# First attention: heads copied along the partitions, probabilities as the stationary operand, and products of zeros

## The chip, the cores and the metric

One Trainium2 chip, all 8 cores. Each core computes its own 2 of 16 sequences with the same program; nothing is exchanged. The metric is the time of one execution on the device in microseconds, that of the slowest core.

## What is computed

Two transformer layers over x (16 x 128 x 256) with a context (16 x 128 x 256). Each part adds to x:

```
x = x + cross_attention_0(layernorm(x), ctx, ctx)   # changed here
x = x + moe_0(layernorm(x))                         # 16 experts, 4 taken
x = x + attention_1(layernorm(x), ctx)              # self and cross, fp8 rounding
x = x + block_1(layernorm(x))                       # causal attention, then a MoE of 8 experts
```

The first attention has no projections. Queries are the normed x, keys and values both the context, and the heads are cut from the token axis: 8 heads of 16 rows, attention between the 256 channels:

```
qh = q.reshape(B, 8, 16, 256); kh = k.reshape(B, 8, 16, 256); vh = v.reshape(B, 8, 16, 256)
qk = einsum('bhdq,bhdl->bhql', qh, kh) / sqrt(16)
sm = softmax(qk, axis=-1)                            # 256 x 256 for each head
ret = einsum('bhql,bhdl->bhdq', sm, vh).reshape(B, 128, 256)
return gamma * ret
```

## The kernel before

The stages follow one another in one program: first attention (`layer0_attention`), MoE "b", second attention ("c"), causal attention ("d"), MoE "e". Each engine has its own instruction list; the order is written by hand with `ticks`, which calls each part of a step with a lag: (3, turn) runs the transposes of step u in tick u + 3. Semaphores connect the engines.

First attention: 16 steps, one for each head of each of the core's 2 sequences. In step u
- DVE (`query`, L354) subtracts the mean from x and multiplies by a column that holds -0.25/std in the rows of head h and zero elsewhere. So all 128 rows of x stay in place and the other heads' rows are zero.
- PE (`scores`, L430) multiplies in f32 with all 128 rows contracted. DVE takes the minimum (`minimum`, L359; the sign is turned), ACT the exponentials with their sums (`exps`, L404), DVE the reciprocals (L366), POOL multiplies the 128x512 probabilities by them (`scale`, L314).
- PE transposes the probabilities (`turn`, L440), ACT evacuates them (`evacuate`, L412), PE multiplies (`weighted`, L452): 32 columns of values (zero for the other head of a pair) are loaded as the stationary operand, and 256 columns of transposed probabilities move. After every fourth head DVE adds gamma times the result to 64 rows of x (`update`, L375).

`keep_clock` (L106) is a number of bf16 products of a tile of zeros, 128 x 128 by 512 columns, whose result nobody reads. Before: 9 ahead of the first attention, 8, 2 and 1 at the head of each MoE.

Weights: `Weights` streams 60 chunks through 16 slots. A chunk is loaded in its upper bf16 part (`load`, L196), negated (`negate_on_vector` L201 on DVE in the first attention, `negate` L210 on ACT after), and the f32 chunk is added to it by an accumulating DMA (`lower`, L219), which gives the lower part. Both are issued by POOL. At most 4 chunks are in flight (RING); `fetch(n)` issues the lower part of n and the upper part of n + 4. BEFORE = 7 chunks are negated by `negate_on_vector` during the first attention (and one at its end); in the MoE "b" each of 16 steps fetches one, except in the steps of PAUSES. From the second attention on, the tables LOADS, LOWERS and NEGATES say in which step each chunk is handled. `ContextHeads` (L871) projects the context in and after the last steps of the MoE "b" with the chunks of x_w (16 to 19).

## Time and profile before

| | |
|---|---|
| median of 3 runs (lowest to highest) | 400.61 us (400.33 to 402.68) |
| the profiled execution, its own time | 402.19 us |
| its span, slowest core (all cores) | 400.4 us (396.0 to 400.4) |
| PE busy | 356.9 us, 89% |
| DVE, ACT, POOL busy | 71%, 63%, 42% |
| first attention | up to 51.1 us |
| MoE "b" | 51.1 to about 126 us |

The profile is that of core 2. PE is TensorE's matmuls, PEld its weight loads, which overlap with matmuls. A time in a row counts from the span's start. Of a matmul the end is modelled, so durations of single matmuls overlap, and the spacing of starts is what they cost. An f32 product of the scores is recorded as two matmuls.

### The profile page before, as it was taken

To read this page: it belongs to the slowest core of one execution; us is meant where nothing else is said; L and a number is where in the kernel's file an instruction comes from. 1 tells how busy PE (TensorE), PEld (TensorE's weight loads), DVE (VectorE), ACT (ScalarE), POOL (GpSimd) and SP (SyncE) were. 2 spreads that over 40 slices of the span, in tenths; PEclk is the share of its full clock that TensorE was granted. 3 is DMA by queue.
4 is the path that set the end of the run, shared out by engine and by line. 5 is a ranking of instruction groups with operands and counts; after the bars stand their busy time and mean duration, and the time that the engine had idled before them with its cause. 6 is when DMAs were issued, how large, how long until landed. Compare 5 with 4: busy or idle time off the path is not lost.

```text
span 400.4 us, 7884 instructions; the slowest of 8 cores (396.0 to 400.4 us)
## 1 busy us (share of the span) xinstructions
PE 356.9 (89%) x2696; PEld 279.6 (70%) x2696; DVE 282.9 (71%) x862; ACT 250.3 (63%) x586; POOL 169.5 (42%) x230
## 2 busy tenths in 40 slices
PE   6899989999998758889999987876889879999996
PEld 3665558888884347778888876444666647888885
DVE  3699668899996666799999999563645546354444
ACT  2665537465556868999999984065867736654331
POOL 3878922232413244765665645264345431310000
PEclk8999989999999887999999999899899998999999
DMA  4999999999996889588586671829999957899000
GB/s 89 124 144 147 144 151 139 153 153 153 151 152 90 124 119 144 72 124 111 74 119 102 94 107 16 128 26 136 152 150 145 134 77 106 116 155 124 2 0 29
DMA packets 20952, 44.81 MB, mean 112 GB/s; under 512 B 4384, under 2 KB 5424, under 8 KB 20912
## 3 DMA queue, kind: packets, MB, share of 16 engines
q0 software_dynamic: 17280, 43.00, 76.6%
q1 hardware_dynamic: 3488, 1.05, 1.5%
q8 instruction: 22, 0.36, 0.4%
q10 hardware_dynamic: 144, 0.26, 0.2%
q14 instruction: 18, 0.15, 0.1%
HBM read 87.03 MB, written 0.26 MB: 218 GB/s over the span
## 4 chain that ended last, share of the span: by engine, by line
PE 33%; issue 21%; DVE 19%; POOL 17%; DMA 5%; ACT 3%; SPq 1%; POOLq 0%; DVEq 0%; ACTq 0%
PE ps L646 14%; PE ps L683 5%; POOL ca_rstd L1256 5%; POOL w_upper L196 4%; DVE ca_nq L1515 4%; POOL w_lower L219 4%; DMA w_upper<-in_e_w 3%; DVE ca_stats L1489 3%; PE ps L1323 2%; DVE ca_y L1554 2%; POOL a_prob L314 2%; PE ps L1382 2%; PE ps L452 2%; PE ps L430 2%; PE ps L1347 1%
## 5 line engine op out<-in xcount | busy, mean ns | idle before, releaser
L646 PE MATMUL ps<-m_XT,w_upper 128*128 128x256 bf16 x512 | 88.3, 278 | 0.2 <-DVE m_XT L737 0.2
L210 ACT ACTIVATE w_lower<-w_upper 128x1536 bf16<-128x1536 bf16 (+2 forms) x52 | 70.1, 1352 | 8.7 <-DMA w_upper<-in_e_w 8.7
L646 PE MATMUL ps<-m_XT,w_lower 128*128 128x256 bf16 x256 | 71.1, 278 | 0.0
L646 PEld LDWEIGHTS ps<-m_XT,w_upper 128*128 128x128 bf16 x512 | 50.9, 100 | 7.8 <-DVE m_XT L737 1.0
L683 PE MATMUL ps<-w_upper,m_hT 128*128 128x256 bf16 x256 | 43.6, 273 | 0.8 <-DVE x L832 0.6
L1323 PE MATMUL ps<-w_upper,ct_xs 128*128 128x256 bf16 (+1 forms) x256 | 36.5, 258 | 3.1 <-DVE ct_xs L1103 2.8
L683 PE MATMUL ps<-w_lower,m_hT 128*128 128x256 bf16 x128 | 34.9, 273 | 0.0
L606 ACT ACTIVATE m_hT<-m_hid 128x512 bf16<-128x512 f32 x32 | 20.0, 626 | 23.7 <-DVE m_hid L798 16.7
L1237 POOL TENSOR_TENSOR ca_prob<-ca_prob,ca_rsum 128x512 f32<-128x512 f32 x16 | 16.8, 1049 | 33.6 <-DVE ca_rsum L1547 33.6
L811 DVE TENSOR_TENSOR m_hT<-m_hid,m_hT 128x512 bf16<-128x512 f32 x32 | 22.0, 687 | 12.7 <-ACT m_hT L606 12.7
L219 POOL DMA_DIRECT2D w_lower<-in_e_w x16 | 14.2, 889 | 38.4 <-ACT w_lower L210 35.4
L1323 PE MATMUL ps<-w_lower,ct_xs 128*128 128x256 bf16 (+1 forms) x128 | 30.0, 258 | 0.0
L1446 ACT ACTIVATE ca_qk<-ps,cs_hw 128x256 f32<-128x256 f32 (+1 forms) x64 | 27.8, 538 | 3.0 <-PE ps L1336 3.0
L1323 PEld LDWEIGHTS ps<-w_upper,ct_xs 128*128 128x128 bf16 x256 | 23.9, 102 | 6.9 <-DVE ct_xs L1103 2.1
L683 PEld LDWEIGHTS ps<-w_upper,m_hT 128*128 128x128 bf16 x256 | 24.9, 98 | 4.6 <-DVE m_hT L811 1.6
L646 PEld LDWEIGHTS ps<-m_XT,w_lower 128*128 128x128 bf16 x256 | 25.5, 100 | 3.5
L219 POOL DMA_DIRECT2D w_lower<-in_b_w x16 | 14.2, 890 | 29.6 <-ACT w_lower L210 28.5
L806 DVE TENSOR_TENSOR m_hid<-ps,m_sig 128x512 f32<-128x512 f32 x16 | 11.1, 691 | 22.2 <-ACT m_sig L598 22.2
L1256 POOL TENSOR_TENSOR ca_rstd<-ca_var,half 128x6 f32<-128x6 f32 x16 | 22.0, 1377 | 10.7 <-DVE ca_var L1507 10.7
L1435 ACT ACTIVATE ca_prob<-ps,ca_nmax 128x128 f32<-128x128 f32 x64 | 22.8, 379 | 5.7 <-DVE ca_nmax L1540 5.7
L1264 POOL TENSOR_TENSOR da_nq<-da_ra,da_rb 128x512 f32<-128x512 f32 (+1 forms) x16 | 14.5, 968 | 23.2 <-DVE da_rb L1531 23.2
L598 ACT ACTIVATE m_sig<-ps 128x512 f32<-128x512 f32 x16 | 9.5, 596 | 23.4 <-PE ps L646 23.1
(230 smaller groups left out, 952.2 us busy)
## 6 DMA issues: line engine op xcount, KB each, us to landing
w_upper<-in_b_w POOLq DMA_DIRECT2D x16, 384.0 KB, 11.1
w_lower<-in_b_w POOLq DMA_DIRECT2D x16, 384.0 KB, 11.1
w_upper<-in_e_w POOLq DMA_DIRECT2D x16, 384.0 KB, 11.0
w_lower<-in_e_w POOLq DMA_DIRECT2D x16, 384.0 KB, 11.8
w_upper<-in_c_w POOLq DMA_DIRECT2D x16, 320.0 KB, 8.5
w_lower<-in_c_w POOLq DMA_DIRECT2D x16, 320.0 KB, 7.2
w_upper<-in_d_w POOLq DMA_DIRECT2D x4, 384.0 KB, 8.1
w_lower<-in_d_w POOLq DMA_DIRECT2D x4, 384.0 KB, 7.8
```

The lines of the kernel that those rows point to most:

```text
L196: pool.dma_start(self.parts[0][:, s, cols], self.chunks[n]).then_inc(self.upper_in[r], 16)
L210: act.activation(self.parts[1][:, s, cols], self.parts[0][:, s, cols], ACT.Copy, scale=-1.0).then_inc(self.negated, 1)
L219: pool.dma_start(self.parts[1][:, s, cols], self.chunks[n], accum_op=ALU.add).then_inc(self.lower_in[r], 16)
L606: act.activation(hT[:, s, 0].rearrange("p f t -> p (f t)"), hid[:, s, :], ACT.Copy).then_inc(h_hi, 1)
L646: mm = pe.matmul(GU[:, 2 * (u % 2) + half, blocks(f)], w.part(a, FIRST + u, at, at + P), XT[:, b, ch, :], start=(ch == 0 and (a, b) == PRO ...
L683: mm = pe.matmul(OUT[:, e % 2 * B + t, 0:D], hT[:, u % 2, b, f, t * P:(t + 1) * P], w.part(a, FIRST + u, at, at + D), start=(part == 0 and ...
L811: dve.tensor_tensor(hT[:, s, 1].rearrange("p f t -> p (f t)"), hid[:, s, :], hT[:, s, 0].rearrange("p f t -> p (f t)"), ALU.subtract).then ...
L1237: eng.tensor_tensor(prob[:, p], prob[:, p], rsum[:, p, :, None].to_broadcast([P, 4, P]), ALU.mult).then_inc(p_ok, 1)
L1256: pool.tensor_tensor(rstd[:, p, :], var[:, p, :], k.half[:, 0:NH], ALU.pow).then_inc(rstd_ok, 1)
L1323: mm = pe.matmul(QKV[:, bank, lo * P:hi * P], tokens(which, xpart, ch, b), weights, start=(ch == 0 and (wpart, xpart) == PRODUCTS[0]), sto ...
L1435: ins = act.activation(prob[:, p, h, :], S[:, h * P:(h + 1) * P], ACT.Exp, bias=nmax[:, p, h:h + 1], scale=-1.0, accum_out=sums[:, p, h:h ...
L1446: ins = act.activation(qk[:, p, a:b, :].rearrange("p h d -> p (h d)"), TQ[:, a // 4, a % 4 * P:(a % 4 + b - a) * P], ACT.Identity, bias=hw ...
```

## The change

In the first attention:
- The normed x and the context (times -1/4) are split into upper and lower bf16 parts. A constant matrix `pick` of zeros and ones, made on DVE, copies the 16 rows of a head into 4 row groups by bf16 products (`spread_pair`, for two heads at once): queries (upper, lower, upper, lower) and contexts (upper, upper, lower, lower), so that 64 contracted rows give all four products of parts. DVE copies the result out of PSUM as bf16 (`stacked`). The scores are then two bf16 products of 64 rows.
- The exponentials no longer sum. The transposed probabilities are the stationary operand of `weighted` and 17 columns move: 16 of values and one of ones, which gives the sums. POOL no longer scales; after the 8 heads of a sequence DVE divides (`divided`), PE transposes back (`turn_out`), and DVE adds gamma times it to all 128 rows of x (`update`).
- Lags of transposes and weighted sum are 2 and 3 instead of 3 and 4. The head mask is gone, gamma is loaded after x and context.
- Products of zeros: 12 instead of 9 at the start, 7 more between the two first spreads and 3 after, 2 in each of ticks 0 and 1, one ahead of the transposes of each step (two in the last two), 4 ahead of the last transposes back, and 10 instead of 8 at the head of each MoE.

In the weight stream BEFORE is 6 instead of 7, PAUSES are (2, 7, 12) instead of (4, 9, 14), and the second attention's tables are one chunk later at their start and the same at their end.

```diff
             for b in range(B):
                 sp.dma_start(self.x[:, b, :], io["x"][:, b, :]).then_inc(self.x_in[b], 16)
-                if b == 0:
-                    for n in names[:2]:
-                        sp.dma_start(self.small[n][:], io[n]).then_inc(self.first_in, 16)
                 sp.dma_start(self.ctxn[:, b, :], io["ctx"][:, b, :]).then_inc(self.ctx_in[b], 16)
-            for n in names[2:]:
+            sp.dma_start(self.small["gamma"][:], io["gamma"]).then_inc(self.first_in, 16)
+            for n in names[1:]:
                 if n == "b_db":
                     sp.wait_ge(self.db_zeroed, 1)
...
-    def keep_clock(self, pe, times):
+    def keep_clock(self, pe, times, bank=3):
         for _ in range(times):
-            pe.matmul(self.ps[:, 3, :], self.still[:, 0:P], self.still[:], start=True, stop=True)
+            pe.matmul(self.ps[:, bank, :], self.still[:, 0:P], self.still[:], start=True, stop=True)
...
-    BEFORE = 7
-    PAUSES = (4, 9, 14)
+    BEFORE = 6
+    PAUSES = (2, 7, 12)
     LOADS = {
-        "c": {**{u: [28 + u] for u in range(8)}, **{u: [27 + u] for u in range(9, 16)}},
+        "c": {u: [27 + u] for u in range(16)},
         "d": {-1: [43, 44], 0: [45, 46], 1: [47], 2: [48, 49], 3: [50], 4: [51], 5: [52], 6: [53], 7: [54]},
         "e": {-1: [55, 56], 0: [57], 1: [58], 2: [59]},
     }
     LOWERS = {
-        "c": {**{u: [24 + u] for u in range(12)}, 13: [36], 14: [37], 15: [38]},
+        "c": {u: [23 + u] for u in range(16)},
         "d": {-1: [39, 40], 0: [41, 42], 1: [43], 2: [44, 45], 3: [46], 4: [47], 5: [48], 6: [49], 7: [50]},
         "e": {-1: [51, 52], **{u: [53 + u] for u in range(7)}},
     }
     NEGATES = {
-        "c": {**{u: [25 + u] for u in range(11)}, 11: [36], 12: [37], 13: [38], 14: [39], 15: [40]},
+        "c": {0: [24], 1: [25, 26], **{u: [25 + u] for u in range(2, 16)}},
...
-    PAIR = 2 * DQ
-    SLOTS = 4
-    HALF = P // 2
+    GROUPS = H // 2
+    COPIES = 4
+    ROWS = COPIES * DQ
+    VC = DQ + 1
     STEPS = B * H
-    FIRST = [0] + [b * H - 6 for b in range(1, B)]
+    PAIRS = STEPS // 2
+    LOGITS, PROBS = 3, 4
+    SCALE = -float(DQ) ** -0.5
     sb = lambda n, s, dt=F32: k.sb(scope, f"a_{n}", s, dt)
     stats = sb("stats", [P, B, 6])
     mv = sb("mv", [P, B, 2])
     rstd = sb("rstd", [P, B])
-    gamma, hmask = k.small["gamma"], k.small["head_mask"]
-    rmask = sb("rmask", [P, H, B])
-    qm = sb("qm", [P, SLOTS, D])
-    vT = sb("vT", [P, DC, H, PAIR])
-    nmax = sb("nmax", [P, SLOTS, DC])
-    sums = sb("sums", [P, SLOTS, DC])
-    rsum = sb("rsum", [P, SLOTS, DC])
-    prob = sb("prob", [P, SLOTS, DC, D])
+    gamma = k.small["gamma"]
+    pick = sb("pick", [P, 2, 2, GROUPS * P], BF16)
+    xn = sb("xn", [P, B, D])
+    parts = sb("parts", [P, 2, 2, B, D], BF16)
+    stack = sb("stack", [P, 2, 2, D], BF16)
+    v = sb("v", [P, DC * B * H, VC])
+    nmax = sb("nmax", [P, LOGITS, DC])
+    prob = sb("prob", [P, PROBS, DC, D])
     probT = sb("probT", [P, 2, DC, D])
-    S, PT, R = ps[:, 0:4, :], ps[:, 4:6, :], ps[:, 6:8, :]
+    rsum = sb("rsum", [P, B, DC * H])
+    att = sb("att", [P, B, DC, P])
+    S, PT, R, RS = ps[:, 0:LOGITS, :], ps[:, 3:5, :], ps[:, 5:7, :], ps[:, 7, :]
+    weighed = lambda b: R[:, b, 0:DC * H * VC].rearrange("p (n c) -> p n c", c=VC)
...
+        pool.wait_ge(made, 3)
+        pool.tensor_copy(v[:, :, 0:DQ], k.ctxT[:].rearrange("p c b (h d) -> p (c b h) d", d=DQ)).then_inc(v_ok, 1)
+        root(1)
+        w.load(pool, 2)
+        w.load(pool, 3)
+        for n in range(w.BEFORE - 1):
+            w.fetch(pool, n)
+            if n == 1:
                 pool.wait_ge(k.ctx_hi, 1)
                 pool.tensor_tensor(k.ctx2[:, 1], k.ctxT[:], k.ctx2[:, 0], ALU.subtract).then_inc(k.ctx_lo, 1)
...
+        dve.memset(pick[:], 0.0).then_inc(picked, 1)
+        dve.wait_ge(picked, 1)
+        dve.wait_ge(k.consts, 1)
+        heads = ident[:].rearrange("p (h r) -> p h r", r=DQ)[:, :, None, :].to_broadcast([P, H, 2, DQ])
+        for part in range(2):
+            for kind, at in ((0, slice(part, COPIES, 2)), (1, slice(2 * part, 2 * part + 2))):
+                ins = dve.tensor_copy(pick[:, kind, part].rearrange("p (h s r) -> p h s r", s=COPIES, r=DQ)[:, :, at, :],
+                                      heads)
+        ins.then_inc(pick_ok, 1)
...
+        def context_lower(b):
+            dve.wait_ge(c_hi, b + 1)
+            dve.scalar_tensor_tensor(out=parts[:, 1, 1, b, :], in0=ctxn[:, b, :], scalar=SCALE,
+                                     in1=parts[:, 1, 0, b, :], op0=ALU.mult, op1=ALU.subtract).then_inc(c_lo, 1)
+        def query_upper(b):
+            dve.wait_ge(rstd_ok, b + 1)
+            dve.tensor_scalar(xn[:, b, :], x[:, b, :], mv[:, b, 0:1], rstd[:, b:b + 1],
+                              ALU.subtract, ALU.mult).then_inc(normed, 1)
+            dve.wait_ge(normed, b + 1)
+            dve.tensor_copy(parts[:, 0, 0, b, :], xn[:, b, :]).then_inc(x_hi, 1)
+        def query_lower(b):
+            dve.wait_ge(x_hi, b + 1)
+            dve.tensor_tensor(parts[:, 0, 1, b, :], xn[:, b, :], parts[:, 0, 0, b, :], ALU.subtract).then_inc(x_lo, 1)
+        def stacked(j):
+            dve.wait_ge(spread, j + 1)
+            if j >= 2:
+                dve.wait_ge(scores_ok, 2 * j - 2)
+            dve.tensor_copy(stack[:, j % 2].rearrange("p k t -> p (k t)"), RS).then_inc(stack_ok, 1)
...
+        def divided(b):
+            dve.wait_ge(pv_ok, H * (b + 1))
+            dve.reciprocal(rsum[:, b, :, None], weighed(b)[:, :, DQ:VC]).then_inc(recip_ok, 1)
+            dve.wait_ge(recip_ok, b + 1)
+            dve.tensor_tensor(att[:, b].rearrange("p c (h d) -> p (c h) d", d=DQ), weighed(b)[:, :, 0:DQ],
+                              rsum[:, b, :, None].to_broadcast([P, DC * H, DQ]), ALU.mult).then_inc(att_ok, 1)
+        def update(b):
+            dve.wait_ge(att_turned, b + 1)
+            dve.wait_ge(k.first_in, k.FIRST)
+            dve.scalar_tensor_tensor(out=x[:, b, :], in0=R[:, b, 0:D], scalar=gamma[:, 0:1], in1=x[:, b, :],
+                                     op0=ALU.mult, op1=ALU.add).then_inc(x_ok, 1)
+        measure(0)
+        context_lower(0)
+        query_upper(0)
+        query_lower(0)
+        stacked(0)
+        def pairs(u):
+            if u % 2 == 1 and u // 2 + 1 < PAIRS:
+                stacked(u // 2 + 1)
+        def others(u):
+            if u == 0:
+                measure(1)
+            elif u == 2:
+                query_upper(1)
+                query_lower(1)
+            elif u == 3:
+                context_lower(1)
+            elif u == STEPS // 2:
                 k.cross.make(dve)
+            elif u == H + 3:
+                divided(0)
+            elif u == H + 5:
+                update(0)
         def negate(u):
-            n = u // 2 - 1
+            n = u // 2 - 2
             if u % 2 == 0 and 0 <= n < w.BEFORE:
                 w.negate_on_vector(dve, n)
-            elif u == STEPS - 1:
-                w.negate_on_vector(dve, w.BEFORE)
-        ticks(STEPS, [(-1, measure), (-1, query), (0, minimum), (1, reciprocal), (1, cross_scales), (3, negate),
-                      (5, update)])
+        ticks(STEPS, [(0, pairs), (0, minimum), (0, others), (0, negate)])
+        w.negate_on_vector(dve, w.BEFORE)
+        divided(1)
+        update(1)
...
+        def exps(u):
+            s, t = u % LOGITS, u % PROBS
+            act.wait_ge(min_ok, u + 1)
+            if u >= PROBS:
+                act.wait_ge(turned, u - (PROBS - 1))
+            for c in range(DC):
+                ins = act.activation(prob[:, t, c, :], S[:, s, c * D:(c + 1) * D], ACT.Exp,
+                                     bias=nmax[:, s, c:c + 1], scale=-1.0)
+            ins.then_inc(exp_ok, 1)
...
-        ticks(STEPS, [(1, exps), (3, evacuate), (1, ctx_upper)])
+        context_upper(0)
+        ticks(STEPS, [(1, exps), (1, others), (2, evacuate)])
     @block.tensor
     def _(pe):
         pe.wait_ge(k.still_ok, 1)
-        k.keep_clock(pe, 9)
+        k.keep_clock(pe, 12)
         pe.wait_ge(k.consts, 1)
+        pe.wait_ge(pick_ok, 1)
+        def spread_pair(j):
+            b, g = j // GROUPS, j % GROUPS
+            if j:
+                pe.wait_ge(stack_ok, j)
+            for kind, ready in ((1, c_lo), (0, x_lo)):
+                if j == 0 and kind == 0:
+                    k.keep_clock(pe, 7)
+                pe.wait_ge(ready, b + 1)
+                for part in range(2):
+                    mm = pe.matmul(RS[:, kind * D:(kind + 1) * D], pick[:, kind, part, g * P:(g + 1) * P],
+                                   parts[:, kind, part, b, :], start=(part == 0), stop=(part == 1))
+            mm.then_inc(spread, 1)
+        def pairs(u):
+            if u % 2 == 0 and u // 2 + 1 < PAIRS:
+                spread_pair(u // 2 + 1)
+            if u < 2:
+                k.keep_clock(pe, 2)
         def scores(u):
-            h, b = u % H, u // H
-            if h == 0:
-                pe.wait_ge(ctx_in[b], 16)
-            pe.wait_ge(q_ok, u + 1)
-            if u >= SLOTS:
-                pe.wait_ge(exp_ok, u - (SLOTS - 1))
+            j, rows = u // 2, slice(u % 2 * ROWS, (u % 2 + 1) * ROWS)
+            pe.wait_ge(stack_ok, j + 1)
+            if u >= LOGITS:
+                pe.wait_ge(exp_ok, u - (LOGITS - 1))
             for c in range(DC):
-                mm = pe.matmul(S[:, u % SLOTS, c * D:(c + 1) * D], qm[:, u % SLOTS, c * P:(c + 1) * P],
-                               ctxn[:, b, :], start=True, stop=True)
+                mm = pe.matmul(S[:, u % LOGITS, c * D:(c + 1) * D], stack[rows, j % 2, 0, c * P:(c + 1) * P],
+                               stack[rows, j % 2, 1, :], start=True, stop=True)
             mm.then_inc(scores_ok, 1)
         def turn(u):
-            pe.wait_ge(prob_ok, u + 1)
+            pe.wait_ge(exp_ok, u + 1)
             if u >= 2:
                 pe.wait_ge(evac_ok, u - 1)
+            if u >= STEPS - 2:
+                k.keep_clock(pe, 2, 3 + u % 2)
+            else:
+                k.keep_clock(pe, 1, 3 + u % 2)
             for lc in range(DC):
                 for qc in range(DC):
                     mm = pe.transpose(PT[:, u % 2, lc * D + qc * P:lc * D + (qc + 1) * P],
-                                      prob[:, u % SLOTS, qc, lc * P:(lc + 1) * P], ident[:])
+                                      prob[:, u % PROBS, qc, lc * P:(lc + 1) * P], ident[:])
             mm.then_inc(turned, 1)
         def weighted(u):
-            h = u % H
+            h, b = u % H, u // H
             pe.wait_ge(evac_ok, u + 1)
-            pe.wait_ge(v_ok, u + 1)
-            if h % 4 == 0 and u >= H:
-                pe.wait_ge(x_ok, (u - 4) // 4)
-            rows = slice(h // 2 * PAIR, (h // 2 + 1) * PAIR)
-            for lc in range(DC):
-                mm = pe.matmul(R[rows, h // 4, 0:D], vT[:, lc, h, :], probT[:, u % 2, lc, :],
-                               start=(h % 2 == 0 and lc == 0), stop=(h % 2 == 1 and lc == DC - 1))
+            if u == 0:
+                pe.wait_ge(v_ok, 1)
+            for qc in range(DC):
+                for lc in range(DC):
+                    mm = pe.matmul(R[:, b, (qc * H + h) * VC:(qc * H + h + 1) * VC],
+                                   probT[:, u % 2, lc, qc * P:(qc + 1) * P], v[:, (lc * B + b) * H + h, :],
+                                   start=(lc == 0), stop=(lc == DC - 1))
             mm.then_inc(pv_ok, 1)
-        ticks(STEPS, [(0, scores), (3, turn), (4, weighted)])
-    return x_ok, 2 * B
+        def turn_out(b):
+            pe.wait_ge(att_ok, b + 1)
+            for c in range(DC):
+                mm = pe.transpose(R[:, b, c * P:(c + 1) * P], att[:, b, c, :], ident[:])
+            mm.then_inc(att_turned, 1)
+        def others(u):
+            if u == H + 4:
+                turn_out(0)
+        spread_pair(0)
+        k.keep_clock(pe, 3)
+        ticks(STEPS, [(0, scores), (0, others), (2, turn), (3, weighted), (0, pairs)])
+        k.keep_clock(pe, 4)
+        turn_out(1)
+    return x_ok, B
...
-        k.keep_clock(pe, 8)
+        k.keep_clock(pe, 10)
```

## Rows read from the trace of the kernel before

**Rows 1.** The page's slices, 40 of 10 us each: PE's busy tenths and granted clock.
```profile
PE   6899989999998758889999987876889879999996
PEclk8999989999999887999999999899899998999999
```
**Rows 2.** Timeline of PE, one step: start us, us, line, operation, out<-moving,stationary, count.
```profile
16.49 1.13 PE L430 MATMUL ps<-ctxn,a_qm 128*128 128x256 f32 x4
17.46 0.60 PE L440 MATMUL ps<-ident,a_prob 128*128 128x128 f32 x4
17.99 1.05 PE L452 MATMUL ps<-a_probT,a_vT 128*32 128x256 f32 x4
18.97 1.13 PE L430 MATMUL ps<-ctxn,a_qm 128*128 128x256 f32 x4
```
**Rows 3.** The chain that ended last, at the head: start us, us, what.
```profile
8.68 1.34 POOL w_upper L196 x2
...
12.49 1.08 POOL a_prob L314
13.62 0.66 PE ps L440 x4
```
**Rows 4.** Timeline of all engines at the head: first moments, root, minimum, exponential.
```profile
4.42 0.43 DVE L341 BATCH_NORM_STATS2 a_stats<-x 128x6 f32<-128x256 f32 x1 [3.28 <-DMA x<-in_x]
...
5.47 0.57 POOL L295 TENSOR_TENSOR a_rstd<-a_rstd,half 128x1 f32<-128x1 f32 x1
...
8.10 0.69 DVE L359 TENSOR_REDUCE a_nmax<-ps 128x2 f32<-128x512 f32 x1 [1.03 <-PE ps L430]
...
8.83 0.47 ACT L404 ACTIVATE a_prob<-ps,a_nmax 128x256 f32<-128x256 f32 x1 [6.37 <-DVE a_nmax L359]
```
**Rows 5.** Groups by line, 0 to 75 us: busy us, mean ns, idle before.
```profile
L314 POOL TENSOR_TENSOR a_prob<-a_prob,a_rsum 128x512 f32<-128x512 f32 x16 | 19.5, 1224 | 4.3 <-DVE a_rsum L366 4.3
L404 ACT ACTIVATE a_prob<-ps,a_nmax 128x256 f32<-128x256 f32 x32 | 14.8, 472 | 11.5 <-DVE a_nmax L359 11.5
L359 DVE TENSOR_REDUCE a_nmax<-ps 128x2 f32<-128x512 f32 x16 | 11.0, 688 | 6.0 <-PE ps L430 5.9
L412 ACT ACTIVATE a_probT<-ps 128x512 f32<-128x512 f32 x16 | 9.6, 597 | 9.9 <-PE ps L440 9.8
L201 DVE TENSOR_SCALAR w_lower<-w_upper 128x1536 bf16<-128x1536 bf16 x8 | 5.8, 720 | 0.3 <-DMA w_upper<-in_b_w 0.3
```
**Rows 6.** The chain at the start of the first MoE (columns as in rows 3).
```profile
56.31 4.09 PE ps L646 x24
60.62 2.62 PE ps L646 x24
```
**Rows 7.** Timeline of PE's weight loads (PEld) in the last MoE's router.
```profile
330.68 0.97 PEld L628 LDWEIGHTS ps<-s_e_rw,m_fT 128*128 128x128 f32 x8 [0.49 <-ACT m_fT L575]
```
**Rows 8.** Timeline of all engines at the end of the first attention.
```profile
48.01 0.66 PE L440 MATMUL ps<-ident,a_prob 128*128 128x128 f32 x4 [0.28 <-POOL a_prob L314]
...
50.55 0.49 DVE L375 SCALAR_TENSOR_TENSOR x<-ps,s_gamma,x 64x256 f32<-64x256 f32 x1 [2.17 <-PE ps L452]
51.14 0.43 DVE L711 BATCH_NORM_STATS2 b_stats<-x 128x6 f32<-128x256 f32 x1
```
**Rows 9.** Stretches: length, busy PE, PEld, DVE, ACT, POOL, clock, DMA share, GB/s.
```profile
52.30:55.50 3.20, 2.03 (x14) 1.41 (x13) 2.27 (x10) 1.50 (x4) 2.67 (x7) 1.00 1.02 155
55.60:59.00 3.40, 3.39 (x16) 2.09 (x16) 2.79 (x17) 1.72 (x3) 0.00 (x0) 0.50 1.02 136
294.50:298.00 3.50, 1.80 (x16) 1.35 (x14) 1.62 (x4) 3.12 (x14) 0.00 (x0) 1.00 1.02 137
```
**Rows 10.** Timelines of POOL and PE, and landings of w_lower from 60 to 140 us.
```profile
112.78 0.87 POOL L219 DMA_DIRECT2D w_lower<-in_x_w  x1 [2.50 <-ACT w_lower L210]
...
131.81 0.59 PE L871 MATMUL ps<-w_upper,ctx 128*128 128x512 bf16 x2
...
DMA to landing us min/median/max: 6.0/9.5/14.2
```

More of the change, by code:

```diff
@@ L282, in _, with root @@
         pool.memset(ident[:], 0.0).then_inc(made, 1)
-        pool.memset(vT[:], 0.0).then_inc(made, 1)
-        pool.wait_ge(made, 3)
+        pool.wait_ge(made, 2)
         pool.affine_select(out=ident[:], in_=ident[:], compare_op=ALU.not_equal, fill=1.0, base=0,
                            pattern=[[-1, P]], channel_multiplier=1).then_inc(k.consts, 1)
-        def root(u):
-            if u not in FIRST:
-                return
-            b = FIRST.index(u)
+        pool.memset(v[:], 1.0).then_inc(made, 1)
+        def root(b):
             pool.wait_ge(moments, 2 * b + 2)
@@ L360, in minimum @@
                               AX.X, ALU.min).then_inc(min_ok, 1)
-        def reciprocal(u):
-            dve.wait_ge(exp_ok, u + 1)
-            if u >= SLOTS:
-                dve.wait_ge(prob_ok, u - (SLOTS - 1))
-            dve.reciprocal(rsum[:, u % SLOTS, :], sums[:, u % SLOTS, :]).then_inc(recip_ok, 1)
-        def update(u):
-            h, b = u % H, u // H
-            if h % 4 != 3:
-                return
-            dve.wait_ge(pv_ok, u + 1)
-            n = h // 4
-            rows = slice(n * HALF, (n + 1) * HALF)
-            dve.scalar_tensor_tensor(out=x[rows, b, :], in0=R[rows, n, 0:D], scalar=gamma[rows, 0:1],
-                                     in1=x[rows, b, :], op0=ALU.mult, op1=ALU.add).then_inc(x_ok, 1)
@@ L395, in ctx_upper @@
+        def others(u):
+            if u == 0:
+                context_upper(1)
+            elif u == 1:
                 act.wait_ge(k.ctxT_in, 16)
                 act.activation(k.ctx2[:, 0], k.ctxT[:], ACT.Copy).then_inc(k.ctx_hi, 1)
-        def exps(u):
-            s = u % SLOTS
-            act.wait_ge(min_ok, u + 1)
-            if u >= SLOTS:
-                act.wait_ge(turned, u - (SLOTS - 1))
-            for c in range(DC):
-                ins = act.activation(prob[:, s, c, :], S[:, s, c * D:(c + 1) * D], ACT.Exp,
-                                     bias=nmax[:, s, c:c + 1], scale=-1.0, accum_out=sums[:, s, c:c + 1])
-            ins.then_inc(exp_ok, 1)
@@ L1631, in laid_out @@
     io["ctxT"] = a["ctx_2048"].reshape(B, P, DC, P).transpose(3, 2, 0, 1)
-    io["head_mask"] = np.where(np.arange(P)[:, None] // 16 == np.arange(8)[None, :], -0.25, 0.0).astype(np.float32)
     io["gamma"] = full(a["L0_xattn_gamma"])
```

61 lines of the change are left out of this document (13 added, 48 removed).

## The prediction

> **What bounds the kernel now.** I read the page's activity slices first [rows 1]: TensorE (PE) is nearly always busy, its granted clock is full almost everywhere, with dips at the head, near 56 us and near 150 us. The first attention ends when DVE writes the last part of x; the next stage's first statistic starts at 51.14 us [rows 8]. So the question is what sets 51.14, and whether the work behind it follows if it comes earlier.
>
> The order of PE in a middle step [rows 2] answers the first part. Scores start at 16.49, transposes at 17.46, the weighted sum at 17.99, the next scores at 18.97: 0.97 + 0.53 + 0.98 = 2.48 us a step, without a hole. The other engines have less: on ACT two exponentials and one evacuation, on DVE a minimum and the masked query, on POOL the scaling of the probabilities, of 1.22 us on average [rows 5]. The chain [rows 3] shows that POOL sets the beginning (the first scaling only at 12.49, behind four weight loads and copies of values) and PE the middle. From the first transpose (13.62) to the end of the last one (48.01 + 0.66 = 48.67) it takes 35.0 us [rows 3, 8], against 15 x 2.48 + 0.66 = 37.9 if every step were full; the last steps have no scores.
>
> The second part: the weight stream. The DMA for the last context chunk's lower part is issued at 112.78, such a transfer lands 9.5 us later in the median and 14.2 at most, and its first product runs at 131.81 [rows 10]: a margin of 5 to 10 us. The MoE between is back to back on PE (24 products of 256 columns in 2.62 us [rows 6], or 0.109 us each). So an earlier start should pass through.
>
> **Price of PE's new step.** A step now has:
> - Scores: 2 bf16 products of 256 columns, 2 x 0.109 = 0.22 us [rows 6], instead of 0.97 [rows 2].
> - Spreading heads into copies: 4 such products for a pair of steps, 0.22 a step.
> - One product of zeros with 512 columns, 0.22 (twice 0.109).
> - 4 f32 transposes as before: 0.53 [rows 2], with the gap to the next block in it.
> - Weighted sum: the probabilities are now what is loaded, and 17 columns move. That is 4 f32 products, each two records, 8 in all. The nearest rows are the router's products, 128x128 f32 loaded and 8 columns moved: their 8 loads take 0.97 us, the last about 0.19 long, so (0.97 - 0.19)/7 = 0.11 each [rows 7]. Eight cost 0.89. Cutting the moved columns from 256 to 17 makes each record cheaper, 0.11 instead of 0.22, but there are twice as many, so nothing is won here.
> - Gaps between blocks. Four 256-column f32 records are 4 x 0.216 = 0.86, the chain's figure being of that size, but the block takes 0.97 [rows 2], so 0.1 stays open where the next block's load isn't hidden. I charge 0.10 for the weighted block and 0.03 for the bf16 ones, which show no gap in the MoE [rows 6]; bounds are 0 and 0.1 for every block.
>
> From the step in which transpose 1 runs to the end of transpose 15 there are 13 scores x 0.25, 17 zero products x 0.216, 15 transposes x 0.535, 14 weighted sums x 0.99 and 5 spreads x 0.47: 3.25 + 3.67 + 8.03 + 13.86 + 2.35 = 31.2 us. Without any gaps it is 27.6; with f32 loads of 0.14 us instead of 0.11 it is 33 or so.
>
> **Do the others keep up?** ACT: two exponentials and an evacuation, about 2 x 0.45 + 0.60 = 1.5 us a step [rows 5], less since no sums are read out. DVE: a minimum 0.69, half a stack copy (bounded by that minimum, which also reads 512 columns of PSUM) 0.35, half a negation of 0.72 [rows 5] 0.36: 1.4 us, with 1.6 us of small products of scales once in the middle. Both are below the 2.2 us of PE. Each score has two steps until its transpose and needs about 0.69 + 0.9 + 0.3. POOL loses its 16 scalings (19.5 us [rows 5]) and keeps the DMA issues and one subtraction. These removals cost and win nothing in the middle, where PE is last; they win at the head.
>
> **Head.** Moments start at 4.42 and the root is done at 5.47 + 0.57 = 6.04 [rows 4]; masks for choosing heads are built before (about 2.5 us of DVE from 0.9 on; hidden before x lands, and 1 us late at most if not). DVE then has context lower part 0.45, normalising 0.4, rounding 0.3, lower part 0.4: 7.6. On PE seven products of zeros stand between the two spreads: 6.6 to 8.2 at full clock. Spread, stack copy (0.7) and first scores take until 9.5, so the first minimum starts about 9.6, where it was 8.10 [rows 4]. 1.5 us are lost. But then no step waits for POOL: exponentials end at 11.1, stack 1 is ready at 11.6 behind the statistics of image 1, transpose 0 runs near 12.2, and the step of transpose 1 begins at 13.05. Uncertain by 0.7 either way; at half clock the twelve and seven products of zeros cost up to 1.5 more.
>
> **Tail.** The last transpose ends at 13.05 + 31.2 = 44.25. Evacuation 0.6 and PE's two weighted sums (2 x 0.99, the first beside the evacuation) lead to 46.3. Then new serial work: reciprocal 0.2, division 0.45, two transposes 0.45, the update 0.49 [rows 8], five hand-overs of 0.05 to 0.1: 48.2. Before it was 51.14 - 48.67 = 2.5 us from the last transpose, now it is 3.95. Four zero products (0.87) lie beside the division, and if it were faster they would be in front. Ten instead of eight at the head of the MoE cost 0.43, hidden in PE's wait for the norm.
>
> Gain at the MoE's start: 51.14 - 48.2 = 2.9 us. With the bounds of the step's price 6.5 down to 1.1, less the head's uncertainty.
>
> **The stream.** One chunk fewer is prefetched (6 for 7) and the three pauses are two steps sooner, so in the MoE a chunk is asked for 1 or 2 steps of 3.93 us later. Followed chunk by chunk with 10 us to landing, the tightest are the context chunks, about 3 to 4 us early, after 2.9 us of gain. The second attention has one more negation at its start, on ACT, beside DVE's work, and ends with the same chunk loaded, so what follows has the same distances as before. I charge nothing; uncovered, one late chunk costs its share of the stream, about 5 us at 0.77 MB. Gamma and the dropped head mask are off the path.
>
> **Sum.** The profiled execution took 402.19 us with a span of 400.4; the median of runs is 400.61. The gain doesn't depend on which one is taken: 400.6 - 2.9 = 397.7.
>
> **The clock.** It decides the rival below. Before 55.6 the profile has 3.2 us with PE busy 2.03 at full clock, with little streaming in it, and then 3.4 us at 0.50 [rows 9], 1.2 instead of 2.4 GHz; the first 24 products of the MoE took 4.09 instead of 2.62, a loss of 1.5 [rows 6]. A new step has 0.66 us of bf16 streams, 0.53 of transposes and 0.99 of loads in 2.2. The stretch from 294.5 to 298.0 is busy for 1.80 of 3.50 us, nine transposes and seven products of 256 columns, at clock 1.00 [rows 9], and this is thinner than a new step. The Trainium skill (TensorE: Matmul & The Clock Gate, Part 4: PE-mode transpose) says that transposes do not count as busy for the clock in the same way; by that rule a new step counts for a third of its time, and the fall to half clock becomes the rival "clock". The stretch at 294.5 speaks against it, as its transposes are half of its work and the clock stayed.
>
> **Rivals.**
> - Cheap blocks: no gaps between blocks and PE never waits. 27.6 instead of 31.2 us: 394.1. For it: the MoE has no gaps [rows 6]. Against it: 2.48 a step shows them with f32 [rows 2].
> - No net change: loads at 0.14 us, a head at half clock, or a late chunk of the stream take back the 2.9 us: 400.6. For it: the margin of 5 to 10 us [rows 10] shrinks. Against it: the rows' loads of 0.11.
> - Clock (slower): the 17-column products leave the array so idle that the clock falls in every other stretch of the attention. At alternating full and half clock the 31.2 us of PE work take 31.2/0.75 = 41.6, 10.4 more: 397.7 + 10.4 = 408. It decides from about 14 us of half clock on (7 us lost, less 2.9, is 1%). Against it: the zero product in each step, and the stretch at 294.5.
>
> **Chances.** My forecast 0.50 (397.7, of its own 395.5 to 400); cheap blocks 0.20; no net change 0.18; clock 0.12. The range runs from the cheap blocks to a little above no change: 394.0 to 402.0. 1% is 4.0 us, about what a measurement tells from nothing. Faster by more than that (below 396.6): cheap blocks and a quarter of my case, 0.33. Slower by more: the clock, 0.10. Within: 0.57.
>
> **What would show it.** In the profile after: steps of 2.1 to 2.3 us on PE with 8 weighted records about 0.11 apart; the first minimum near 9.6; the MoE's first statistic near 48.2; no wait of ACT's negations or PE for weight transfers in the MoE; granted clock 1.00 from 12 to 47 us. Wrong would be steps set by DVE or ACT, a clock of 0.5 inside the attention, or a gain at 48 us that is gone by the second attention.

## The result, and the profile after

The changed kernel takes 413.6 us in the median of 4 runs (413.12 to 414.35), beside 400.47 us of the kernel before on the same chip: a ratio of 1.0365, 95% interval 1.0293 to 1.0436. I had forecast 397.7 us, with a range of 394.0 to 402.0. The profiled execution took 413.79 us. Ratios, here and below, leave out executions in which one die as a whole is slower than the other or that are over 1.5% above the fastest (of this kernel they keep 414.35, 413.12 and a fifth run of 416.17), so they can differ from what the medians give.

First the cores, each with its span and its mean granted clock:

```profile
core 3: 411.9 us, clock 0.930
core 4: 406.9 us, clock 0.941
core 5: 389.4 us, clock 0.978
core 6: 390.7 us, clock 0.969
```

The program, the chip and the execution are the same, yet two cores need 390 us, below my forecast, and six need 407 to 412 at a lower clock. In each of the four other executions four or five cores are slow, other ones each time. The kernel's time is that of its slowest core. The page's slices (of core 3, answering to [rows 1]) say where:

```profile
PE   8979999999999955889999997788599879999996
PEclk9995559999999987899999999999699998999999
```

The three digits of 5 are the new thing, inside the first attention, while PE's busy share stays at 9: it works without rest at half speed. PE's timeline on core 3 shows the beginning:

```profile
25.96 0.60 PE L485 MATMUL ps<-ident,a_prob 128*128 128x128 f32 x4
26.40 0.96 PE L496 MATMUL ps<-a_v,a_probT 128*128 128x17 f32 x8
30.22 0.60 PE L471 MATMUL ps<-a_stack 64*128 64x256 bf16 x2 [2.85 <-DVE a_stack L353]
...
31.16 1.06 PE L485 MATMUL ps<-ident,a_prob 128*128 128x128 f32 x4
32.01 1.73 PE L496 MATMUL ps<-a_v,a_probT 128*128 128x17 f32 x8
...
34.53 0.60 PE L471 MATMUL ps<-a_stack 64*128 64x256 bf16 x2
```

PE had a hole of 2.85 us, waiting for a stack copy of DVE (L353). Behind it each block takes nearly double: the four transposes 1.06 for 0.60, the eight records of the weighted sum 1.73 for 0.96. DVE's timeline shows why its copy was late:

```profile
23.52 0.69 DVE L357 TENSOR_REDUCE a_nmax<-ps 128x2 f32<-128x512 f32 x1 [0.91 <-PE ps L471]
28.29 0.20 DVE L1090 RECIPROCAL cs_inv<-s_c_in_scale 128x8 f32<-128x8 f32 x1 [4.08 <-DMA s_b_db<-in_b_db]
...
29.48 0.68 DVE L353 CAST a_stack<-ps 128x512 bf16<-128x512 f32 x1
```

L1090 is the first of the small products of scales for the cross attention, which stand in step 8. They wait for one semaphore that counts all small transfers; the last of these is b_db (16 KB), which the products don't read. Before, step 8 came at 28.3 us and b_db was there (issued at 11.9 to 12.9, it lands 10.9 to 13.7 us later over the eight cores, by 26.0 at the latest). Now step 8 comes at 24. The DMA view gives KB and us from issue to landing, of core 3 and of core 6:

```profile
s_b_db<-in_b_db SPq DMA_DIRECT2D x1, 16.0 KB, 16.6
```

```profile
s_b_db<-in_b_db SPq DMA_DIRECT2D x1, 16.0 KB, 8.2
```

On cores 5 and 6 it lands in 7.6 and 8.2 us and nothing waits; on the others it takes 15.7 to 19.0, and DVE waits 3.4 to 7.4 us. Those are the six slow cores. The stretches of cores 3 and 6 beside each other (columns as in rows 9):

```profile
20.00:30.00 10.00, 7.36 (x62) 5.91 (x60) 4.16 (x15) 4.58 (x10) 2.73 (x4) 0.98 1.06 154
30.00:40.00 10.00, 9.78 (x42) 7.32 (x43) 4.95 (x10) 3.49 (x8) 2.74 (x4) 0.50 1.00 139
...
60.00:70.00 10.00, 9.07 (x45) 5.41 (x45) 5.93 (x23) 1.61 (x5) 2.90 (x7) 0.81 0.17 14
```

```profile
20.00:30.00 10.00, 9.68 (x80) 7.80 (x82) 6.35 (x19) 6.34 (x15) 5.21 (x7) 1.00 1.06 156
30.00:40.00 10.00, 9.84 (x82) 8.34 (x82) 6.40 (x13) 6.62 (x15) 3.35 (x5) 1.00 1.07 166
```

From 30 to 40 us both PEs are busy all the time; one gets through 42 records, the other through 82. On core 3 the half clock lasts from 29.6 to 63.7 us, to the products of zeros that close the attention. The MoE's first statistic (L770) tells what the stage cost, first core 3, then core 6; it was 51.14 [rows 8]:

```profile
64.13 0.43 DVE L770 BATCH_NORM_STATS2 b_stats<-x 128x6 f32<-128x256 f32 x1
```

```profile
44.08 0.42 DVE L364 TENSOR_TENSOR a_att<-ps,a_rsum 128x256 f32<-128x256 f32 x1
44.56 0.44 PE L504 MATMUL ps<-ident,a_att 128*128 128x128 f32 x2
...
45.04 0.48 DVE L370 SCALAR_TENSOR_TENSOR x<-ps,s_gamma,x 128x256 f32<-128x256 f32 x1 [0.53 <-PE ps L504]
45.63 0.43 DVE L770 BATCH_NORM_STATS2 b_stats<-x 128x6 f32<-128x256 f32 x1
```

So core 3, with a wait of 4.1 us, starts the MoE 18.5 us later than core 6 without one. The two cores without a wait gain on themselves before: core 6 from 50.34 to 45.63, 4.7 us, and core 5 from 50.47 to 47.56, 2.9 us (it has half clock from 44.4 to 48.0). Two things have to be shown: that the wait is the cause, and why the clock doesn't come back.

### The profile page after: what moved, and what is told of

Its sections match the earlier page's. It is cut to its first block, busy times and chain, and to the rows that moved or that the text cites. A ratio compares the mean times of both kernels' runs of the same rounds, so it can differ in the third digit from the quotient of the medians.

```text
span 411.9 us, 8021 instructions; the slowest of 8 cores (389.4 to 411.9 us)
## 1 busy us (share of the span) xinstructions
PE 371.5 (90%) x2807; PEld 296.4 (72%) x2807; DVE 274.5 (67%) x850; ACT 249.1 (60%) x557; POOL 149.8 (36%) x199
## 4 chain that ended last, share of the span: by engine, by line
PE 40%; DVE 19%; issue 16%; POOL 11%; DMA 7%; ACT 3%; SPq 2%; DVEq 0%; POOLq 0%; ACTq 0%
PE ps L705 14%; PE ps L742 5%; POOL ca_rstd L1315 5%; DVE ca_nq L1574 4%; DMA s_b_db<-in_b_db 4%; PE ps L496 3%; PE ps L1382 3%; DVE ca_stats L1548 3%; POOL w_upper L194 3%; DMA w_upper<-in_e_w 3%; PE ps L1441 3%; POOL w_lower L217 2%; PE ps L1406 2%; DVE ca_y L1613 2%; SPq L87 2%
## 5 line engine op out<-in xcount | busy, mean ns | idle before, releaser
L705 PE MATMUL ps<-m_XT,w_upper 128*128 128x256 bf16 x512 | 87.1, 276 | 0.5 <-DVE m_XT L796 0.5
L208 ACT ACTIVATE w_lower<-w_upper 128x1536 bf16<-128x1536 bf16 (+2 forms) x53 | 71.4, 1356 | 5.9 <-DMA w_upper<-in_e_w 5.9
L742 PE MATMUL ps<-w_lower,m_hT 128*128 128x256 bf16 x128 | 34.9, 273 | 0.0
L104 PE MATMUL ps<-still 128*128 128x512 bf16 x91 | 30.2, 448 | 1.2 <-DVE still L99 1.2
```

Of the source, the lines that this page charges most:

```text
L104: pe.matmul(self.ps[:, bank, :], self.still[:, 0:P], self.still[:], start=True, stop=True)
L208: act.activation(self.parts[1][:, s, cols], self.parts[0][:, s, cols], ACT.Copy, scale=-1.0).then_inc(self.negated, 1)
L705: mm = pe.matmul(GU[:, 2 * (u % 2) + half, blocks(f)], w.part(a, FIRST + u, at, at + P), XT[:, b, ch, :], start=(ch == 0 and (a, b) == PRO ...
L742: mm = pe.matmul(OUT[:, e % 2 * B + t, 0:D], hT[:, u % 2, b, f, t * P:(t + 1) * P], w.part(a, FIRST + u, at, at + D), start=(part == 0 and ...
```

## Experiments

The theory: step 8's wait for b_db makes a hole in PE's work; the clock falls; and the new steps, busy but with little streaming (few columns moved in a given time), can't raise it again. The edits are against the changed kernel unless it is said otherwise. They ran in three groups, each on one chip and with its own runs of the kernel before: 399.67 us beside the products in step 14, the filled hole, the run without zero products and the early scales; 399.43 beside the own semaphore, the first run of two products, both ends and the pauses; 401.33 beside the rest.

**The products of scales in step 14** (this kernel is called scales_late below).

```
-            elif u == STEPS // 2:
+            elif u == STEPS - 2:
                 k.cross.make(dve)
```

> The changed kernel with one edit: the small products of the second attention's scales, which wait for all small transfers, are made in step 14 of the first attention instead of step 8. Theory A (the wait on DVE stops TensorE, the clock falls in that hole and the attention's own products cannot raise it again): no wait, no half clock inside the attention on any core, 389 to 391 us, like the two cores of the changed kernel whose small transfers had landed in time. Rival B (the new steps are too thin for the clock wherever they run, and the hole only chose the moment): the clock still falls on several cores between 15 and 45 us, over 400 us.

Measured: 395.06 us, ratio 0.9891 [0.9867, 0.9914]. All cores have spans of 390.9 to 393.2 us (expected were 389 to 391) and first statistics at 45.7 to 46.9, though b_db took 20.2 us on core 4. Core 3, whose 20 to 30 and 30 to 40 us answer to the rows above:

```profile
20.00:30.00 10.00, 10.00 (x82) 7.84 (x82) 5.64 (x10) 6.56 (x15) 5.00 (x7) 1.00 1.07 159
30.00:40.00 10.00, 10.00 (x82) 8.30 (x81) 7.44 (x21) 6.40 (x15) 3.46 (x5) 1.00 1.05 156
```

One line moved turns 3.7% slower into 1.1% faster. The wait at this place is the cause of the whole loss. This version is faster than both kernels, though by less than 2% than the one before.

**The scales' transfers on a semaphore of their own**, the products left in step 8.

```
+        self.scales_in, self.SCALES = self.sem("scales_in"), 16 * sum(n.startswith("c_") for n in names)
+        self.SMALL -= self.SCALES
...
-                sp.dma_start(...).then_inc(self.small_in, 16)
+                sp.dma_start(...).then_inc(self.scales_in if n.startswith("c_") else self.small_in, 16)
...
-        dve.wait_ge(k.small_in, k.SMALL)
+        dve.wait_ge(k.scales_in, k.SCALES)
```

> The changed kernel with the six small transfers of the scales (c_...) on a semaphore of their own, for which step 8's products of scales wait; all other small transfers are still waited for where the MoE begins. If step 8 waits only for the last small transfer, b_db, which these products don't read: no wait at 24 us, no half clock in the attention on any core, first MoE statistic near 46, and 394 to 396 us as with the products moved to step 14. Rival: the scales' own transfers, or DVE's own work at step 8, also hold it: then a wait of over 1 us stays at 24 to 28 us, the clock falls, and the time stays near 413.

Measured: 396.1 us, ratio 0.99 [0.987, 0.9931]. The products run at 23.6 to 24.5 us on every core without a wait, while b_db takes up to 20.8 us (core 4), and the first statistics are at 45.4 to 46.4. So it was the data of another stage that held them, not their own and not DVE's work.

**The hole filled with work:** 24 products of zeros in step 10, ahead of PE's wait for the stack.

```
-            pe.wait_ge(stack_ok, j + 1)
             if u >= LOGITS:
                 pe.wait_ge(exp_ok, u - (LOGITS - 1))
+            if u == 10:
+                k.keep_clock(pe, 24, u % LOGITS)
+            pe.wait_ge(stack_ok, j + 1)
```

> The changed kernel with the wait kept, and 24 products of zeros (24 x 0.216 = 5.2 us) on TensorE ahead of the scores of step 10, where it stops for the late stack. Theory A, in the form that the idleness of TensorE and not the wait itself costs the clock: the clock stays full in the attention on nearly all cores, the wait of 4 to 7 us remains as time, 392 to 397 us. Rival (the clock falls through something else, such as the DVE or the DMA traffic at that moment): half clock from about 29 us on as before, 411 us or more.

Measured: 401.33 us, ratio 1.0035 [1.0015, 1.0055]; 3 of 12 runs at 413 to 415. The time misses the 392 to 397 us that I expected: the 24 products take 5.3 us on every core, with or without a wait, and my expectation left that out. The profiled execution, one of the three, shows both outcomes. PE of core 7 and of core 3:

```profile
27.04 5.34 PE L104 MATMUL ps<-still 128*128 128x512 bf16 x24
32.31 0.39 PE L473 MATMUL ps<-a_stack 64*128 64x256 bf16 x2
```

```profile
26.79 5.34 PE L104 MATMUL ps<-still 128*128 128x512 bf16 x24
35.06 0.60 PE L473 MATMUL ps<-a_stack 64*128 64x256 bf16 x2 [2.93 <-DVE a_stack L353]
```

Core 7's DVE waited for b_db too (until 30.11), but PE had work over it: no fall behind it, and the first statistic at 51.94, beside 51.1 to 51.8 on the six cores without a wait. (Cores 7 and 2, with and without a wait, both have 3.4 us of half clock from 48.9 on.) On core 3 b_db came at 33.1, a hole of 2.93 us was left, and the clock was half from 34.9 to 69.0: span 413.3. The late transfer alone costs next to nothing; PE's idling costs.

**Without the zero product of each step**, with the scales in step 14.

```
-            else:
-                k.keep_clock(pe, 1, 3 + u % 2)
```

> Scales made in step 14, and the one product of zeros in each of steps 0 to 13 left out. If the product in each step is what holds the clock, it falls inside the attention and the time is over 400 us. If the step's own products suffice once there is no hole, 14 x 0.216 = 3.0 us are saved against the kernel with the late scales: 386 to 388 us.

Measured: 414.55 us, ratio 1.0344 [1.0293, 1.0395]. Core 3 (columns as in rows 9):

```profile
10.00:17.00 7.00, 6.76 (x49) 4.46 (x48) 6.65 (x14) 5.64 (x14) 2.03 (x4) 1.00 0.97 131
17.40:40.00 22.60, 22.60 (x103) 17.76 (x102) 8.45 (x14) 8.19 (x19) 6.70 (x9) 0.50 0.96 138
```

No long hole and no wait for b_db, and PE busy for 6.76 of 7.00 us, yet the clock falls at 17.2 us and stays at half until 68.4, on cores 3 and 4. Over the six executions it is two to five cores. The other six have spans of 389 to 392 and start the MoE 2.1 us sooner than with the zeros, counted from each core's first minimum. So these steps alone don't hold the clock safely, and the zero product, 0.22 us a step, buys that. That 2.1 us are gained where 14 products of 0.216 make 3.0 is below what I expected.

**The kernel before with its scales in step 5**, so that it waits as well.

```
-            if u == STEPS // 2:
+            if u == 5:
                 k.cross.make(dve)
```

> The kernel before with the same products of scales made in step 5 instead of step 8, so that DVE waits for the small transfers there too (about 4 to 7 us). Theory A with its second half (what is lacking in the new steps is the streaming that raises the clock again): the clock may fall for one stretch of 3.4 us, then the f32 products of 256 columns raise it again; 404 to 409 us. Rival (any such hole keeps the clock down for the rest of the attention, in either kernel): half clock until about 60 us, over 420 us.

Measured: 403.24 us, ratio 1.0118 [1.0076, 1.016]. That is a little less than the 404 to 409 expected. All eight cores wait 3.2 to 4.7 us; behind it two of them have one fall, of 3.4 us. Core 0:

```profile
26.20:29.40 3.20, 3.20 (x10) 1.43 (x8) 3.20 (x6) 2.33 (x9) 3.20 (x5) 0.50 0.66 78
29.60:40.00 10.40, 10.40 (x51) 6.57 (x52) 9.61 (x15) 6.25 (x20) 8.37 (x14) 1.00 0.98 130
```

The old steps, with eight f32 records of 256 columns each, have the clock back after 3.4 us. The wait costs 1.2% here and 4.8% in the new kernel (1.0365 over 0.9891). The holes that it leaves on PE aren't the same, though: 1.6 to 3.1 us here, 2.2 to 6.2 in the new kernel. And the old kernel falls less often: two of its four holes of 2.1 us and more (2.13 and 2.39, not 2.77 and 3.14) brought a fall, while all 18 such holes in the profiles of the new kernel and its variants did.

**Twenty products of zeros behind the hole:** step 10, after PE's wait for the stack. The edit is that of the filled hole, with 20 for 24 and behind the wait.

> The changed kernel, its wait in step 8 left as it is, with 20 products of zeros of 512 columns in step 10, directly after PE's wait for stack 5 and ahead of that step's scores. They cost 20 x 0.216 = 4.3 us at full clock, up to 8.6 at half. If the clock stays low only because the new steps stream too little to raise it: on cores with a hole the half-clock stretch ends within the burst, 4 to 9 us after it began, and the steps behind it then keep the full clock; such a core takes 390 + 4 of hole + 4.3 of burst + some 3 at half clock = 400 to 403, a core without a hole 394 to 395. Rival: what holds the clock down is not PE's own stream, or it falls back as soon as the steps return: a half-clock stretch up to the attention's end near 68, and 416 to 420.

Measured: 406.26 us, ratio 1.0119 [1.0076, 1.0163]. Core 7, with the longest wait (7.23 us), PE's timeline and three stretches:

```profile
33.44 6.95 PE L104 MATMUL ps<-still 128*128 128x512 bf16 x20 [6.00 <-DVE a_stack L353]
40.32 0.39 PE L473 MATMUL ps<-a_stack 64*128 64x256 bf16 x2
...
41.30 0.96 PE L498 MATMUL ps<-a_v,a_probT 128*128 128x17 f32 x8
```

```profile
31.70:38.40 6.70, 4.96 (x12) 1.79 (x13) 2.28 (x11) 0.84 (x2) 1.45 (x2) 0.50 0.71 86
38.60:48.00 9.40, 9.40 (x71) 6.62 (x69) 4.97 (x10) 3.98 (x9) 2.86 (x4) 1.00 0.61 79
48.00:60.00 12.00, 12.00 (x92) 9.35 (x91) 5.31 (x13) 5.18 (x11) 1.74 (x3) 1.00 1.02 166
```

On all four cores that fell (1, 2, 4 and 7) the clock is back inside the burst, 6.8 us after the fall, and the same new steps then keep it to the attention's end. With holes of 3.6 to 6.0 us (2.2 to 6.2 in the changed kernel) and 4.3 us of added work, a slow core takes 399.6 to 402.9 in place of 407 to 412, as expected. The kernel's time, 406.26, is that of the slowest of eight: in most other executions this core has a span of 402 to 405. So the new steps hold a clock that they didn't raise by themselves on any of the seven cores that fell in their midst (six of the changed kernel, core 3 of the filled hole).

**Two and three products of zeros in each step** in place of one, the wait left in step 8 (`keep_clock(pe, 2, ...)`, `keep_clock(pe, 3, ...)`).

> The changed kernel, its wait in step 8 left as it is, but two products of zeros with 512 columns in each step in place of one. If what keeps the clock low after the hole is that a new step streams too little to bring it back: the clock falls at the hole as before but comes back within some 10 us, the cores with a wait lose 4 to 8 us in place of 20, and the time is 400 to 406 us, with 3 us of it for the 14 added products. Rival: once fallen the clock stays down until the attention's end whatever a step streams: then the half-clock stretch stays 34 us long or gets longer, since each added product costs 0.43 us at half clock: 416 to 422.

> The kernel two_zeros once more, for a second profile of eight cores, as its times spread from 398 to 426 and one profile showed only one core with a fall, which ended after 13.6 us. If two products of zeros usually bring the clock back: every fall in the attention ends within 15 us. If they only sometimes do: some core has a half-clock stretch of 25 us or more and a span of 408 or more. By the spread of the times I give the second two thirds.

> The changed kernel, wait in step 8 left, with three products of zeros with 512 columns in each step in place of one: PE streams 0.65 of 2.5 us at full clock in zeros alone. If more columns in each step raise the clock again: no half-clock stretch in the attention over 15 us on any core, and 399 to 404 us, 6 of it for the added products less what they hide of the wait. If it makes no difference to the recovery: a stretch of 30 us or more on a core with a wait, 415 or more.

Measured: 412.63 (398.34 to 426.49, 6 runs) and 418.52 (3 runs) for two, where I had expected 400 to 406: a miss, and too scattered for a ratio. Three: 408.23, ratio 1.0103 [1.0042, 1.0164], above the 399 to 404 expected. In the two profiles with two products five cores fell; three came back after 13.6, 17.1 and 17.1 us, two only after 37.6 and 41.0. With three, both fallen cores were back after 13.6. After a hole no core came back inside the steps with one product, three of five did with two and two of two with three: added columns in each step seem to make the recovery likelier, on few cores. Against solid streaming they are a poor means, as every core pays 3 us per product.

**The zeros at the two ends**, with the scales in step 14: first all of the change's own away at head and tail (9 for 12 at the start; none between the spreads, ahead of step 0 or in steps 0 and 1; the tail as next), then those of the tail alone (1 for 2 ahead of the last transposes, none for 4 ahead of the divided sums', 8 for 10 in the MoE).

> The kernel with the scales' products in step 14 (395.1 us), without the change's added zeros at the two ends of the attention: 9 products of zeros at the start in place of 12, none between the first two spreads, none in steps 0 and 1 and ahead of step 0, one in place of two ahead of the last two transposes, none ahead of the divided sums' transposes, and 8 in place of 10 at the MoE's start. The one in each step stays. If they are needed for the clock: half clock from about 9 or 17 us on at least on some cores, and 408 us or more. If they only cost their own time: some 12 products of 0.22 us at the head are gone, of which up to 2 us lay on the path, and the time is 393 to 395. My theory gives the first two thirds of its weight, as steps with thin work cannot raise the clock again once it is down.

> The kernel with the scales' products in step 14 (395.1 us), of the zeros at the ends only those of the tail taken away: one in place of two ahead of the last two transposes, none in place of four ahead of the divided sums' transposes, 8 in place of 10 at the MoE's start; the head keeps all of its own. The run without either end had its long half-clock stretches from the head on. So no half clock before 44 us here; at the tail a stretch of 3.4 us at half clock on most cores, which costs the MoE's first products up to 2 us, less 0.2 to 0.9 us for the products saved: 394.5 to 397.5 us.

Measured: without both 420.72 us, ratio 1.0516 [1.0476, 1.0555]; without the tail's 396.48, ratio 0.9888 [0.9845, 0.993]. So the head's are indispensable. Core 0 without them:

```profile
10.00:20.00 10.00, 9.44 (x42) 7.25 (x44) 5.28 (x11) 5.55 (x13) 3.14 (x5) 0.50 0.98 150
```

It stays at half until 74.3 us, as cores 3, 4 and 7 do, with first statistics at 72 to 73 in place of 46. Here no late transfer is involved: PE idles in several short holes before the steps begin. But the other four cores start at half clock as well and come back, at 14.4 to 17.6 us. Core 5:

```profile
15.18 0.61 PE L104 MATMUL ps<-still 128*128 128x512 bf16 x1
15.58 1.06 PE L478 MATMUL ps<-ident,a_prob 128*128 128x128 f32 x4
16.43 1.25 PE L489 MATMUL ps<-a_v,a_probT 128*128 128x17 f32 x8
17.62 0.39 PE L467 MATMUL ps<-a_stack 64*128 64x256 bf16 x2
```

So a core that starts the steps at half clock isn't bound to stay there. All four rose during the first steps, which have no weighted sum yet, or only its first; no core of this run that was at half clock behind them came back before the attention's end. Why cores 1, 2, 5 and 6 rose there and 0, 3, 4 and 7 didn't stays open. The tail's zeros are worth nothing that I can measure: seven of eight cores do show 3.4 to 6.8 us of half clock between 43.9 and 53.8, but the first statistics (45.4 to 46.5) and the total are those of scales_late.

**The stream's pauses** at steps 4, 9 and 14 again, with the scales in step 14 (`PAUSES = (4, 9, 14)`).

> The kernel with the scales' products in step 14 (395.1 us), with the weight stream's three pauses at steps 4, 9 and 14 again in place of 2, 7 and 12. My prediction charged nothing for the stream, so no difference: 394 to 396 us. Rival: the earlier pauses clear the queues for the small transfers or the evenly spaced loads matter: then b_db lands at another time, or a step of the attention or of the MoE waits for weights, at 397 us or more.

Measured: 394.81 us, ratio 0.9889 [0.985, 0.9927], as with the new pauses. Where they stand doesn't matter, and b_db still takes either 5.5 to 9.8 or 15.1 to 16.7 us.

## Why the prediction was wrong

**The step that failed** is "Do the others keep up?". I charged DVE with "1.6 us of small products of scales once in the middle" and compared sums of busy time per step. I took only their work (0.7 us on core 3), not their wait (4.08 us there): in moving step 8 from 28.3 to 24 us the change also moved them past the landing of b_db. The kernel's own line says what they wait for, every small transfer, and the trace of before had the issue (11.9 to 12.9 us) and the landing (10.9 to 13.7 later, so 23 to 26). Set against my own step price (step 8 at 13.05 + 5 x 2.23 = 24.2), they would have shown a wait of up to 1.8 us. That alone would hardly have turned the sign: in the runs with two and three products six cores waited 1.6 to 2.6 us, PE's holes behind it were 1.0 us at most, and no clock fell. That b_db would take 15.7 to 19.0 us on six cores I could not have read there. With it fell the sign "granted clock 1.00 from 12 to 47 us", which I had counted on without asking what a hole would do.

**The clock**: my rival had the right engine, place and sign, a chance of 0.12 and the price of alternating stretches, 10.4 us. What happened is one stretch of 34 us without any alternation, started by a hole: scales_late has the same 17 columns and no fall. On core 3 the first statistic came at 64.13 against 45.84 without the wait, 18.3 us, of which 2.85 are the hole. My argument against it, that the stretch at 294.5 [rows 9] is thinner and keeps its clock, was true and spoke to another question: it showed that thin work can keep a full clock, not that it gets one back. The rule of the Trainium skill (TensorE: Matmul & The Clock Gate, Part 4: PE-mode transpose) that transposes don't count as busy in the same way agrees with the run without zero products, where PE was busy for 6.76 of 7.00 us and the clock fell; it can't be told there from the part of the 17-column records.

**What held**, read from the scales_late run (core 3) where nothing waits:
- Price of the step. Two steps take 4.21 us (scores at 16.86 and 21.07), 2.10 each, in the forecast 2.1 to 2.3 but below the 2.23 that my terms give. By the spacing of starts the weighted sum is 0.81 to 0.90 for 0.99 and the transposes 0.44 for 0.535; the scores are 0.32 for 0.25 and a spread 0.53 for 0.47. From the step of transpose 1 to the end of transpose 15 it is 12.59 to 42.22, 29.6 us for 31.2 and for 27.6 without gaps: the gaps are there, behind the bf16 blocks and not behind the weighted sums, and they are smaller than charged. That the sum comes out near is in part luck, as its errors have both signs, and it left out the two transposes back of the first sequence (0.27 us).
- Head. The changed kernel's first minimum ran at 9.33 on core 3 (9.20 here), forecast 9.6 (8.10 before, [rows 4]); the step of transpose 1 begins at 12.59, forecast 13.05.
- Tail. 42.22 to 45.84 is 3.6 us, forecast 3.95. With 0.5 us of the head and 1.6 of the steps this is why the MoE starts at 45.8 and not at 48.2.
- The stream. The 5.8 us gained at the MoE's start on core 3 (51.66 to 45.84) arrive (5.1 in the mean of the eight cores): the kernel's time is 4.6 lower. No late chunk appears, and the pauses make no difference.

So with the wait out of the way the change gives 395.1, 2.6 us below my forecast and inside my range; the kernel before took 399.67 beside it, a gain of 4.6 us for the 2.9 forecast. Most of the difference at the MoE's start is what I charged too high for the step, the head and the tail. The sign of the real result comes from the one wait that I didn't follow.

## What to carry to other kernels

When a stage gets faster, list what it waits for by time of day, not by work: every semaphore wait that moves earlier, with the landing of the last thing it counts, whether it is read or not. A semaphore that counts many transfers should be waited for where all of them are needed, or be split. And if PE's steps are made thin, ask two questions of the clock: whether they keep it, and whether they would win it back after one hole; where they wouldn't, put solid streaming ahead of the steps and behind any wait that may be long.

## What the hardware showed that I had not expected

- The granted clock depends on what came before. The same new steps ran at 1.00 for 30 us (core 6 and every core of scales_late) and at 0.50 for 34 to 41 us with PE 100% busy; which one depends mostly on the level at which they began. The exceptions are the run without the ends' zeros, where four of eight cores rose in the first steps, and the run without zero products, where two fell from full clock.
- What stood on PE when it rose: 4 products of 512 columns and the first of ten more at the attention's end (63.7 us, changed kernel), 20 in step 10 (6.8 us after the fall), the old steps of 256-column f32 products (3.4 us).
- b_db, 16 KB, lands 4.7 to 11.4 or 13.1 to 21.3 us after its issue in the new kernel and its variants, on different cores each time, beside 10.9 to 13.7 before. What decides it stays open; the stream's pauses don't.
- In the run without the ends' zeros core 7 has a granted clock of 1.00 in the records from the start and yet steps with 1.73 us for the weighted sum, the figure of half clock, and the MoE's first statistic at 73.4. Core 5 of that run is like it until 17.6 us. The durations agree with the time lost, so the clock's record seems to be missing there before its first change.
